# Counts between a node tile's products and a running key maximum, with statistics for four token tiles at once

## The chip, the cores and the metric

The kernel runs on one core of one Trainium2 chip. The metric is device time in microseconds (us) of one execution, inputs and outputs in HBM. Three timed runs of the kernel before gave 5491.90, 5498.62 and 5499.14 us; the median is 5498.62 us.

## The reference, cut to what matters

Two layers of a graph block work on 6250 nodes with 256 features and 200000 edges that are sorted by their target; every edge has one of 8 types.

```python
xn = layernorm(x)
# layer 0: relational mean by (target, type), a linear attention over all nodes, slice attention
cnt  = segment_sum(1, dst * 8 + type)                      # edges per node and type
x    = x + relu(einsum(segment_sum(xn[src], dst*8+type) / max(cnt, 1), W) + xn @ W_root + bias)
k    = softmax(xn @ Wk, axis=nodes)                        # per key column, over all nodes
x   += ((xn @ Wq) @ blockdiag(k.T @ (xn @ Wv))) * sigmoid(gelu(LN(xn) @ Wg1 + bg1) @ Wg2 + bg2) @ Wproj + bproj
x    = x + slice_attention(layernorm(x))
# layer 1: mean over the neighbours, an attention with normalised keys, a mixture of 8 experts
xn   = layernorm(x)
x    = x + xn @ w_self.T + b_self + (segment_sum(xn[src], dst) / max(deg, 1)) @ w_neigh.T + mix(xn)
t    = layernorm(x)
w, e = top_k(softmax(t @ router_w.T), 2); w /= w.sum()
return x + t + sum_over_the_two(w * (gelu(t @ w1[e] + b1[e]) @ w2[e] + b2[e]))
```

The softmax over the nodes needs a number per key column that keeps the exponentials finite. Any such number gives the same result, since it cancels between the weighted sum and its denominator.

## The kernel before, in words

The nodes lie in 49 tiles of 128 rows (the last has 106). Every engine has its own written-out stream of instructions, `sp`, `pool`, `act`, `dve` and `pe`, and runs it in order; there is no scheduler. Semaphores order the engines: `upto(step, n)` names the semaphore and the count that say that `step` has been done n times, and `due` leaves out waits that are trivially met in the first rounds. Between two stages `phase_end` lets all engines wait for each other. Loops that run on the chip hold two tiles in a body and end in a branch on each engine.

Stages by the trace: a setup to about 104 us; the **node pass** to 617.9 us; the **first gather**, with the attention's keys, to about 2588 us (its DMAs run from 625.2 us); the slice attention to about 3060; the **second gather** to 5036; the **token pass** (router) from 5042 to 5175; the experts to the end.

**Node pass.** For tile t, DVE computes mean and variance of the input (L1382, L1385, L1387), POOL the reciprocal root (L895), DVE the normalised tile (L1412). PE transposes it (L1963), ACT copies the transposed tile out of PSUM (L1009), and PE multiplies it with eight relation matrices, as four products of 512 columns in banks 0 to 3 (L2047, two matmuls of 128x512 each, two rows each in the profile). ACT moves each product to SBUF (L1001) before it copies the next transposed tile, and SP stores the products as `y_table`. PE then multiplies the tile with the key weights (L2062), and DVE keeps the column maxima over the tile (L1428); after the last tile they become one row `negmax` (L1435, L2068, L1437). Beside this PE **counts** edges per node and type: for each of a tile's 9 groups of 512 edges DVE writes a one-hot of targets (L1391, 128x512) and one of types (L1391, 128x32), and PE multiplies the two in four small matmuls of 8 columns (L2030) into bank 7, at a column that depends on the data. That column is a register, read from the table `cnt_at` (L591, TENSOR_LOAD). PE counts tile t+1 while it works on tile t: groups 0 to 3 behind the transposes, groups 4 to 8 behind the key product, each lot with its own register load (4 and 5 values).

**First gather.** POOL issues one indirect DMA (L693) for 128 edges after another. A body of the loop takes four groups of edges and, for 49 of the 111 bodies, one tile of the attention's keys: PE adds `negmax` and the key product (L2103, L2105), ACT takes the exponential, and PE accumulates the context in PSUM over all bodies (L2123).

**Token pass.** A pipeline over the 49 tiles: DVE statistics (L1914 to L1918), POOL reciprocal root (L951), DVE three small scales (L1910 to L1912), ACT output rows (L1194) and normalised rows (L1196), PE transposes (L1963), ACT copy (L1201), PE router product (L2382, `c_r`), ACT copy of the 8 logits (L1204). After each batch of tiles DVE ranks the choices and POOL scatters the rows by expert. SP stores the output rows, and issues the loads of the expert weights ahead of all of them.

Of the kernel before, what the change touches and what calls it, by code (L numbers as in the profile page):

```python
# [17 lines left out]
FP32 = mybir.dt.float32  # L18
# [38 lines left out]
BATCH = (8, 8, 8, 8, 8, 6, 3)  # L57
NBT = len(BATCH)
BFIRST = tuple(sum(BATCH[:b]) for b in range(NBT))
BMAX = max(BATCH)  # L60
CAPT = NT + 1
# [9 lines left out]
def build(nc, x, src, dst, etype, gnn0_w, gnn0_root, gnn0_bias, mix_wqkv, mix_wq_t, mix_wproj, mix_bproj,  # L71
# [5 lines left out]
    with ctx:  # L77
# [11 lines left out]
        for steps in (  # L89
                "n0_t n0_xnt n0_xn n0_var n0_rstd n0_init n0_gst n0_gag n0_gmv n0_st n0_ag n0_km n0_km_mm "  # L90
                "n0_y_mm0 n0_y_mm1 n0_y_mm2 n0_y_mm3",
                "m1_k_mm m1_v_mm m1_ek m1_v m1_ctx_mm m1_root m1_ga m1_gate m1_hg m1_hg_t m1_hgt m2_xb m2_g_mm m2_sig m2_pr m2_prt_mm m2_prt m2_f_mm m2_out",
# [5 lines left out]
                "c_st c_ag c_var c_rstd c_x34 c_x4 c_x4_t c_x4t c_r_mm c_r c_small"):  # L98
# [37 lines left out]
        for lane, first, count_, then_ in (  # L136
                ("early_0", "ct_oh", 2 * NT * CPT, "s_t_mm"), ("early_1", "ct_mm", NT * CPT, "s_xt"), ("early_2", "g0_toh", NPR + 3, "s_h_mm"),
                ("early_3", "g0_look_mm", NPR + 2, "s_h"), ("early_4", "g0_wsel", NPR + 1, "s_y_mm"), ("early_5", "g0_wgt", NPR + 1, "s_y"),
                ("early_7", "w0_in", 16 * 9, "w_moe_in"), ("early_8", "gate_w", 4, "s_t"),
                ("early_9", "gate_w_mm", 2, "r_exp"), ("early_a", "gate_b", 1, "r_sel"), ("early_b", "kmax", 1, "r_pos"),  # L140
                ("early_c", "kmax_mm", 1, "r_rank_mm"), ("early_d", "negmax", 1, "r_tiles"), ("early_e", "zerob", 1, "r_count_mm")):
            take_turns(lane, first, count_)
            take_turns(lane, then_, 0)
        for j in range(4):
            take_turns(f"load_{j}" if j < 2 else f"store_c_{j - 2}", f"s_out{j}", 0)
# [150 lines left out]
        kmax = ar.take(NT * KC).rearrange("p (t k) -> p t k", k=KC)  # L296
        kmax1 = ar.take(KC)
        negmax = ar.take(C, FP32, 1)
# [15 lines left out]
        c_oh = [ar.take(GRP * P, BF16).rearrange("p (j n) -> p j n", j=GRP) for _ in range(CPT)]  # L314
        c_toh = [ar.take(GRP * R, BF16).rearrange("p (j n) -> p j n", j=GRP) for _ in range(CPT)]
# [28 lines left out]
        m_ek = ar.take(C)  # L344
        m_v = ar.take(2 * (P + 1))
# [87 lines left out]
        d_t1 = ar.take(4 * C).rearrange("p (j n) -> p j n", j=4)  # L433
        kv_at = ar.at
# [13 lines left out]
        desc8 = ar.take(8)  # L448
        base16 = ar.take(16)
        base3 = ar.take(16, BF16, 3)  # L450
        base_f = ar.take(16, FP32, 3)
        base_p = ar.take(16, BF16, 3)
        upto8 = ar.take(64).rearrange("p (e j) -> p e j", j=8)
# [7 lines left out]
        own_row = ar.take(2)  # L461
        nrdeg = ar.take(NT)
        rdeg2 = ar.take(NT)
# [3 lines left out]
        c_scale = ar.take(NT * 3).rearrange("p (t k) -> p t k", k=3)  # L467
# [20 lines left out]
        c_x34 = [ar.take(C) for _ in range(4)]  # L488
# [3 lines left out]
        s_h = [[ar.take(P) for _ in range(KC)] for _ in range(4)]  # L492
        assert ar.at < after_norm0
# [7 lines left out]
        s_x = [ar.take(XW) for _ in range(SPB)]  # L501
        s_t = [ar.take(C) for _ in range(4)]
        s_y = [ar.take(C) for _ in range(4)]
        ar = Arena(0)
# [33 lines left out]
        def first_tiles():  # L538

            for u in range(NT + 12):  # L540
                yield [u - k if 0 <= u - k < NT else None for k in range(5)], u
# [167 lines left out]
        def _(sp):  # L709
# [106 lines left out]
            sp.dma_start(w1_sb, w1.rearrange("e (k p) n -> p e k n", p=P)).then_inc(sem("w_moe_in"), 16)  # L816
            sp.dma_start(w2_sb, w2.rearrange("e (k p) n -> p e k n", p=P)).then_inc(sem("w_moe_in"), 16)
# [7 lines left out]
            for t in range(NT):  # L825
                sp.wait_ge(*upto("c_x34", t + 1))
                r = rows_of(t)
                sp.dma_start(out[t * P:t * P + r, :], c_x34[t % 4][0:r, :]).then_inc(sem(f"s_out{t % 4}"), 16)
# [26 lines left out]
        def _(pool):  # L855
# [92 lines left out]
            for (t, _, _, _, _), u in first_tiles():  # L948
                if t is not None:
                    pool.wait_ge(*upto("c_var", t + 1))  # L950
                    pool.tensor_tensor(c_rstd[:, t:t + 1], c_veps[:, t:t + 1], mhalf[:, 0:1], ALU.pow).then_inc(sem("c_rstd"), 1)  # L951
                for b_ in range(NBT):
                    if u == BFIRST[b_] + BATCH[b_] + 9:
# [16 lines left out]
            for j in range(4):  # L970
                pool.wait_ge(*upto(f"s_out{j}", 16 * len(range(j, NT, 4))))
# [18 lines left out]
        def _(act):  # L990
# [3 lines left out]
            for t, s, n in skewed(act):  # L994
# [7 lines left out]
                if t[0] is not None:  # L1002
                    t_, s_, n_ = t
                    act.wait_ge(*upto("n0_t", t_ + 1))
                    if due(t_ - 1):
                        act.wait_ge(*upto("n0_km_mm", t_ - 1))
# [27 lines left out]
            for i, m1, m2 in gather_bodies(act):  # L1034
                groups = windows(act, i * BPB + BPB, BPB, grp, G - 1)
                for h in range(BPB):
# [4 lines left out]
                    if m1 is not None and h == 1:  # L1041
                        act.wait_ge(*upto("m1_k_mm", m1 + 1))
                        if due(m1):
                            act.wait_ge(*upto("m1_ctx_mm", m1))
                        act.activation(m_ek, bank[4][:, 0:C], ACT.Exp).then_inc(sem("m1_ek"), 1)
                        act.wait_ge(*upto("m1_v_mm", m1 + 1))
                        alone(act)
                        if not is_last(m1):
                            load_keys(m1 + 1)
                    if m1 is not None and h == 3:  # L1050
# [138 lines left out]
            for (_, _, ta, tb, tc), u in first_tiles():  # L1189
                if ta is not None:  # L1190
                    act.wait_ge(*upto("c_small", 3 * (ta + 1)))
                    if due(ta - 3):
                        act.wait_ge(*upto(f"s_out{ta % 4}", 16 * (ta // 4)))
# [1289 lines left out]
```

## Time and profile before

| what | value |
|---|---|
| median of three timed runs | 5498.62 us (5491.90 to 5499.14) |
| profiled execution, and its span | 5486.26 us, 5484.5 us |
| busy PE / DVE / ACT / POOL | 4069.0 / 2568.0 / 1610.6 / 3415.4 us |
| mean granted TensorE clock | 0.888 of full speed |
| node pass, first to last product start | 110.9 to 598.8 us |
| first gather, first to last indirect DMA | 625.2 to about 2588 us |
| token pass | 5042 to 5175 us |

The span is the time from the first to the last instruction of one profiled execution; a further 1.8 us lie around it. Busy shares are means over stages that have different limits, so each stage is read by itself. PE, DVE, ACT and POOL are TensorE, VectorE, ScalarE and GpSimd; PEld is the weight load of a matmul, PEldq and ACTq are the sequencers of those engines, on which register loads and waits run. Rows of PE are pipelined: the next one starts before the modelled end of the last.

### The profile page before, as it was taken

To read this page: it belongs to the slowest core of one execution; us is meant where nothing else is said; L and a number is where in the kernel's file an instruction comes from. 1 tells how busy PE (TensorE), PEld (TensorE's weight loads), DVE (VectorE), ACT (ScalarE), POOL (GpSimd) and SP (SyncE) were. 2 spreads that over 40 slices of the span, in tenths; PEclk is the share of its full clock that TensorE was granted. 3 is DMA by queue.
4 is the path that set the end of the run, shared out by engine and by line. 5 is a ranking of instruction groups with operands and counts; after the bars stand their busy time and mean duration, and the time that the engine had idled before them with its cause. 6 is when DMAs were issued, how large, how long until landed. Compare 5 with 4: busy or idle time off the path is not lost.

```text
span 5484.5 us, 95070 instructions
## 1 busy us (share of the span) xinstructions
PE 4069.0 (74%) x18582; PEld 2913.6 (53%) x18583; DVE 2568.0 (47%) x8279; ACT 1610.6 (29%) x3841; POOL 3415.4 (62%) x3613
## 2 busy tenths in 40 slices
PE   4999777777777777776899767677766666665678
PEld 2555455556655555554556544455554444443557
DVE  6888655555555556665784322222211111112635
ACT  0222111111210000000223344455544444444534
POOL 0111477777777777777101477777777777775687
PEclk8999899998999889998999899989988888887599
DMA  2333455545455555554224433333333333334466
GB/s 79 133 126 126 130 139 143 140 140 142 143 146 160 160 159 160 161 156 128 84 73 135 132 113 113 112 112 113 112 113 112 113 113 113 114 108 133 128 121 105
DMA packets 398863, 691.25 MB, mean 126 GB/s; under 512 B 96400, under 2 KB 275392, under 8 KB 391796
## 3 DMA queue, kind: packets, MB, share of 16 engines
q0 software_dynamic: 171360, 435.98, 28.9%
q10 hardware_dynamic: 135244, 125.67, 7.9%
q1 hardware_dynamic: 92168, 128.55, 7.4%
q8 instruction: 37, 0.61, 0.0%
q14 instruction: 54, 0.44, 0.0%
HBM read 559.36 MB, written 130.78 MB: 126 GB/s over the span
## 4 chain that ended last, share of the span: by engine, by line
POOL 46%; issue 24%; PE 20%; DMA 5%; DVE 2%; SPq 1%; POOLq 1%; ACT 1%; ACTq 0%; DVEq 0%
POOL arena L693 45%; PE bank L2047 6%; DMA arena<-y_table,arena 3%; PE bank L2225 2%; PE bank L2275 2%; PE bank L2216 2%; PE bank L2030 1%; PE bank L1963 1%; PE bank L2414 1%; DMA out_x<-arena 1%; PE bank L2062 1%; PE bank L2382 1%; PE bank L2423 1%; PE bank L2287 1%; POOL out_x L963 1%
## 5 line engine op out<-in xcount | busy, mean ns | idle before, releaser
L2081 PE MATMUL bank<-arena 128*128 x7040 | 2046.0, 443 | 1076.8 <-SPq L518 843.4
L2081 PEld LDWEIGHTS bank<-arena 128*128 128x128 f32 x7040 | 1479.5, 219 | 1518.6 <-issue 1299.0
L693 POOL DMA_INDIRECT arena<-y_table,arena x1564 | 1492.6, 954 | 485.9 <-issue 462.5
L693 POOL DMA_INDIRECT arena<-z_table,arena x1564 | 1478.8, 946 | 492.3 <-issue 473.0
L1467 DVE TENSOR_TENSOR acc<-acc,bank 128x256 f32 x880 | 367.9, 418 | 1231.7 <-PE bank L2081 1215.2
L1149 ACT ACTIVATE arena<-iota,dl_t 128x128 f32<-128x128 f32 x1768 | 558.6, 387 | 263.1 <-PE bank L2343 260.8
L1511 DVE TENSOR_SCALAR arena<-iota,dl_t,arena 128x128 f32<-128x128 f32 x1764 | 501.0, 363 | 61.0 <-DVE arena L1506 32.9
L1153 ACT ACTIVATE arena<-arena,ones 128x512 f32<-128x512 f32 x442 | 318.9, 722 | 320.2 <-PE bank L2081 282.7
L895 POOL TENSOR_TENSOR arena<-arena,mhalf 128x1 f32<-128x1 f32 x49 | 50.1, 1023 | 510.7 <-DVE arena L1387 510.7
L2047 PE MATMUL bank<-arena 128*128 128x512 f32 x784 | 356.1, 608 | 7.8 <-issue 7.6
L1482 DVE TENSOR_SCALAR arena<-arena,node_at 128x512 bf16<-128x512 uint16 x443 | 163.9, 370 | 303.3 <-DMA arena<-dst_rows 292.7
L1391 DVE TENSOR_TENSOR arena<-iota,dl_t 128x512 bf16<-128x512 f32 x441 | 302.6, 686 | 6.3
L2047 PEld LDWEIGHTS bank<-arena 128*128 128x128 f32 x784 | 147.5, 193 | 178.3 <-issue 178.3
L1001 ACT ACTIVATE arena<-bank 128x512 f32<-128x512 f32 x196 | 117.3, 598 | 368.8 <-PE bank L2047 368.8
L1391 DVE TENSOR_TENSOR arena<-iota,typ_t 128x32 bf16<-128x32 f32 x884 | 175.5, 199 | 106.0 <-issue 98.2
L963 POOL DMA_INDIRECT out_x<-arena x112 | 174.9, 1561 | 62.0 <-issue 42.3
L2090 PEld LDWEIGHTS bank<-rc,arena 128*128 128x128 bf16 x1768 | 110.6, 102 | 166.1 <-issue 117.6
L1497 DVE TENSOR_TENSOR arena<-arena,bank 128x96 f32<-128x96 bf16 x441 | 109.2, 248 | 183.4 <-PE bank L2090 123.2
L1069 ACT ACTIVATE arena<-bank 128x256 f32<-128x256 f32 x49 | 18.9, 385 | 546.5 <-PE bank L2156 546.5
L1963 PE MATMUL bank<-ident,arena 128*128 128x128 f32 x616 | 124.4, 284 | 65.4 <-DMA arena<-xn_by_expert 51.1
L916 POOL TENSOR_TENSOR arena<-arena,mhalf 128x1 f32<-128x1 f32 x49 | 26.9, 549 | 222.0 <-DVE arena L1387 222.0
L2090 PE MATMUL bank<-rc,arena 128*128 x1768 | 115.5, 177 | 66.6 <-DVE arena L1497 50.2
(397 smaller groups left out, 5069.7 us busy)
## 6 DMA issues: line engine op xcount, KB each, us to landing
arena<-dst_rows ACTq DMA_DIRECT2D x444, 128.0 KB
y_table<-arena SPq DMA_DIRECT2D x49, 1024.0 KB
arena<-xn_t ACTq DMA_DIRECT2D x196, 128.0 KB
arena<-y_table,arena POOLq DMA_INDIRECT x1564
arena<-z_table,arena POOLq DMA_INDIRECT x1564
arena<-xn_by_expert SPq DMA_DIRECT2D x112, 129.5 KB, 2.5
xn_t<-arena ACTq DMA_DIRECT2D x98, 128.0 KB, 3.8
slice_weights_t<-arena ACTq DMA_DIRECT2D x49, 256.0 KB, 2.0
```

The source lines that it names most:

```text
L693: pool.indirect_dma_start(out=ring[:, at_:at_ + C], out_offset=None, in_=table, in_offset=bass.IndirectOffsetOnAxis(ap=idx_s[:, k:k + 1], ...
L963: pool.indirect_dma_start(out=out[:, :], out_offset=bass.IndirectOffsetOnAxis(ap=s_x[h].bitcast(I32)[:, C:C + 1], axis=0), in_=s_y[h % 4], ...
L1149: act.activation(sq[:, j, :], iota[:, :], ACT.Square, scale=-1.0, bias=span(dl_t, g * GRP + j, 1)).then_inc(sem("g1_sq"), 1)
L1153: act.activation(oh[h], sq, ACT.Relu, scale=-1.0, bias=ones[:, 0:1]).then_inc(sem("g1_oh"), 1)
L1391: return dve.tensor_tensor(v, iota[:, 0:wide].unsqueeze(1).broadcast_to([P, GRP, wide]), span(values, g * GRP, GRP).unsqueeze(2).broadcast ...
L1467: dve.tensor_tensor(at(acc, w), at(acc, w), bank[h % 2][:, 0:C], ALU.add).then_inc(sem(pre + "_add"), 1)
L1482: dve.tensor_scalar(oht[h], drow[h], col(node_at, g), None, ALU.is_equal).then_inc(sem("g0_oh"), 1)
L1511: dve.tensor_scalar(woh[b_][:, j, :], iota[:, :], span(dl_t, g * GRP + j, 1), wgt[b_][:, j:j + 1], ALU.is_equal, ALU.mult).then_inc(sem("g ...
L1963: last = pe.transpose(dst_[:, P * k:P * k + P], src_[:, P * k:P * k + P], ident[:, :])
L2047: last = mm(bank[b_][:, :], xnt[s_][:, P * k:P * k + P], w_all[:, k, 512 * b_:512 * b_ + 512], start=k == 0, stop=k == KC - 1)
L2081: last = mm(bank[h % 2][:, 0:C], lhs[:, j, :], rows_, start=j == 0, stop=j == GRP - 1)
L2090: last = mm(bank[7][:, 3 * R * j:3 * R * (j + 1)], oht[h][:, P * j:P * j + P], at(rc3, w), start=True, stop=True)
```

## The change

Three places are changed.

In the node pass the key product, its maxima and `negmax` are gone. The counts of tile t stand between the products of tile t itself: two groups behind each of the first three products, three behind the last. The transposes of tile t+1 stand ahead of the last product. One register load of nine values at the start of a tile takes the place of the loads of four and of five. The one-hots have two sets of buffers, and the nine small one-hots of types become one of 128x288.

In the first gather the keys of a tile are made transposed, DVE takes their maxima and a running maximum, ACT takes the exponential with that as bias, PE turns the result back, and the context is taken up in SBUF after each tile, with what was there before scaled down by `m_keep`. The context product moves from quarter 2 of the body to quarter 3.

In the token pass the scales are made for 2, 3, and then always 4 tiles at once; the logits are copied by DVE; the output rows have 8 buffers in place of 4; the expert weights are loaded in 16 pieces of 256 KB between the stores of the output rows; the batches are 8, 8, 8, 7, 6, 5, 4, 3 and no longer 8, 8, 8, 8, 8, 6, 3; and the router's tables are made at the start of the second gather.

```diff
-BATCH = (8, 8, 8, 8, 8, 6, 3)
+BATCH = (8, 8, 8, 7, 6, 5, 4, 3)
+QUAD = (2, 3) + (4,) * 11
...
# sp, token pass
-            sp.dma_start(w1_sb, w1.rearrange("e (k p) n -> p e k n", p=P)).then_inc(sem("w_moe_in"), 16)
-            sp.dma_start(w2_sb, w2.rearrange("e (k p) n -> p e k n", p=P)).then_inc(sem("w_moe_in"), 16)
...
+                if t % 5 == 2 and t // 5 < NE:
+                    sp.dma_start(w1_sb[:, t // 5, :, :], w1[t // 5, :, :].rearrange("(k p) n -> p k n", p=P)).then_inc(sem("w_moe_in"), 16)
+                if t % 5 == 4 and t // 5 < NE:
+                    sp.dma_start(w2_sb[:, t // 5, :, :], w2[t // 5, :, :].rearrange("(k p) n -> p k n", p=P)).then_inc(sem("w_moe_in"), 16)
...
# act, first gather
-                        act.wait_ge(*upto("m1_k_mm", m1 + 1))
+                        act.wait_ge(*upto("m1_gap", m1 + 1))
...
-                        act.activation(m_ek, bank[4][:, 0:C], ACT.Exp).then_inc(sem("m1_ek"), 1)
+                        for k in range(KC):
+                            act.activation(m_ekt[:, P * k:P * k + P], bank[4][:, P * k:P * k + P], ACT.Exp, bias=m_low[:, k:k + 1]).then_inc(sem("m1_ekt"), 1)
+                        act.activation(m_keep, m_gap, ACT.Exp).then_inc(sem("m1_ekt"), 1)
...
+                    if m1 is not None and h == 2:
+                        act.activation(m_ek, bank[6][:, 0:C], ACT.Copy).then_inc(sem("m1_ek"), 1)
# dve, node pass
-                    one_hots(c_oh[k], P, dl_t, g).then_inc(sem("ct_oh"), 1)
-                    one_hots(c_toh[k], R, typ_t, g).then_inc(sem("ct_oh"), 1)
+                    one_hots(c_oh[s][k], P, dl_t, g).then_inc(sem("ct_oh"), 1)
...
# dve, first gather
+                    dve.tensor_reduce(m_red, bank[4][:, 0:C].rearrange("p (k n) -> p k n", k=KC)[:, :, 0:r], AX, ALU.max, negate=True).then_inc(sem("m1_red"), 1)
+                    dve.tensor_tensor(m_low, m_old, m_red, ALU.min).then_inc(sem("m1_low"), 1)
+                    dve.tensor_tensor(m_gap, m_low, m_old, ALU.subtract).then_inc(sem("m1_gap"), 1)
+                    dve.tensor_copy(m_old, m_low).then_inc(sem("m1_old"), 1)
...
+                for k in range(KC):
+                    dve.scalar_tensor_tensor(m_ctx[:, k, :], m_ctx[:, k, :], m_keep[:, k:k + 1], bank[2 + k][:, 0:P + 1],
+                                             ALU.mult, ALU.add).then_inc(sem("m1_acc"), 1)
...
# dve, token pass
+                    if u == QFIRST[q] + QUAD[q] + 1:
+                        dve.wait_ge(*upto("c_rstd", q + 1))
+                        dve.scalar_tensor_tensor(c_shift[:, sl], c_mv[:, sl, 0], -1.0, c_rstd[:, sl], ALU.mult, ALU.mult).then_inc(sem("c_small"), 1)
+                        dve.tensor_tensor(c_both[:, sl], c_rstd[:, sl], rdeg[:, sl], ALU.add).then_inc(sem("c_small"), 1)
...
+                    dve.wait_ge(*upto("c_r_mm", tc + 1))
+                    dve.tensor_copy(logits[:, tc, :], bank[6 + tc % 2][:, 0:8]).then_inc(sem("c_r"), 1)
# pe, node pass
+                ws = windows(pe, t_ * CPT, CPT, cnt_at, (NT - 1) * R)
+                pe.wait_ge(*upto("n0_xnt", t_ + 1))
+                for b_, ks in enumerate(((0, 1), (2, 3), (4, 5), (6, 7, 8))):
...
+                    count(t_, s_, ks, ws)
+                    if b_ == 2 and t[0] is not None:
+                        turn(*t)
```

PE, node pass, before: the end of the first lot of counts, the key product, the second register load and the start of the second lot (bank is PSUM; arena is SBUF; the last number is how often).

```order
L2030 MATMUL bank<-arena 128x8 x4
L2062 MATMUL bank<-arena 128x128 x4
L591 ISA
L591 TENSOR_LOAD cnt_at
L2028 ISA
L2030 ISA
L2030 MATMUL bank<-arena 128x8 x4
```

The load stands behind a lot of counts and a key product, with counts behind it. The same engine in the changed kernel, around the transposes of the next tile (L2004), which stand ahead of the last product (L2093):

```order
L2072 MATMUL bank<-arena 128x8 x4
L2077 REGISTER_ALU
L2004 MATMUL bank<-ident,arena 128x128 x2
L2091 REGISTER_ALU
L2093 MATMUL bank<-arena 128x512 x2
```

The transposes have moved from behind the fourth product to behind the counts of the third. Then, on PE in the changed kernel, the third group of counts (L2072) behind the last product, and what stands between it and the first product of the next tile:

```order
L2069 REGISTER_ALU
L2072 ISA
L2072 MATMUL bank<-arena 128x8 x4
L611 ISA
L611 TENSOR_LOAD cnt_at
L2091 ISA
L2093 MATMUL bank<-arena 128x512 x2
```

The one load of a tile has moved to the border between two tiles, behind the last product and its counts, and the next product stands behind it. On DVE, in the token pass before, the instructions of one tile:

```order
L1910 TENSOR_TENSOR arena<-arena,rdeg 128x1
L1911 TENSOR_SCALAR arena<-arena 128x1
L1912 TENSOR_SCALAR arena<-arena,rdeg 128x1
L1914 BN_STATS arena<-acc 128x6
L1916 BN_AGGR arena<-arena 128x2
L1918 TENSOR_SCALAR arena<-arena 128x1
```

And on DVE in the changed kernel, where the scales of four tiles are made:

```order
L1962 COPY arena<-bank 128x8
L1946 SCALAR_TENSOR_TENSOR arena<-arena 128x4
L1947 TENSOR_TENSOR arena<-arena,rdeg 128x4
L1950 BN_STATS arena<-acc 128x6
L1952 BN_AGGR arena<-arena 128x2
```

The three scales of a tile have become two instructions for four tiles, and the copy of the logits, which waits for PE's router product, stands in DVE's stream ahead of them.

## Rows read from the trace of the kernel before

**Rows 1.** Busy time of each engine in stretches (us; granted clock PEclk).
```profile
core 0: us, PE busy (x) PEld busy (x) DVE busy (x) ACT busy (x) POOL busy (x), PEclk, DMA share, GB/s
122.00:332.00 210.00, 203.25 (x1298) 113.52 (x1296) 185.86 (x547) 56.04 (x105) 33.12 (x42) 1.00 0.36 132
332.00:342.00 10.00, 9.66 (x40) 4.51 (x39) 8.33 (x25) 2.11 (x4) 1.59 (x2) 0.83 0.26 92
...
1400.00:1500.00 100.00, 76.06 (x406) 61.14 (x404) 62.19 (x229) 19.95 (x29) 75.63 (x81) 0.95 0.49 144
```

**Rows 2.** Chain of waits of the node pass: start, length, what (three pieces).
```profile
110.88 8.84 PE bank L2047 x16
122.11 6.98 PE bank L2047 x16
...
332.82 8.82 PE bank L2047 x16
```

**Rows 3.** Timeline of PE in the node pass: start, us, operation, [idle before].
```profile
301.55 1.16 PE L2030 MATMUL bank<-arena 128*128 128x8 bf16 x20 [0.23 <-issue]
302.57 7.13 PE L2047 MATMUL bank<-arena 128*128 128x512 f32 x16
309.53 0.38 PE L1963 MATMUL bank<-ident,arena 128*128 128x128 f32 x2
309.75 0.55 PE L2030 MATMUL bank<-arena 128*128 128x8 bf16 x16
310.15 1.14 PE L2062 MATMUL bank<-arena 128*128 128x128 f32 x8
312.38 1.55 PE L2047 MATMUL bank<-arena 128*128 128x512 f32 x3 [0.34 <-issue]
...
598.78 7.10 PE L2047 MATMUL bank<-arena 128*128 128x512 f32 x16
```

**Rows 4.** Register loads, line L591: duration min/median/max ns, first and last start.
```profile
L591 PEldq TENSOR_LOAD <-cnt_at x98: 336/1005/1247, 104.8 to 596.7; - x98
...
L591 ACTq TENSOR_LOAD <-tile_exp x15: 290/2235/2817, 5175.0 to 5471.5; - x15
```

**Rows 5.** PE's sequencer, lines L591 and L2028, in two short windows.
```profile
L591 PEldq FUSED_REGOPS  x1: 51/51/51, 309.9 to 309.9; - x1
...
L2028 PEldq FUSED_REGOPS  x1: 51/51/51, 307.8 to 307.8; - x1
```

**Rows 6.** Timeline of ACT, first tile and behind the product of 302.57.
```profile
106.87 0.39 ACT L1009 ACTIVATE arena<-bank 128x256 f32<-128x256 f32 x1
...
309.73 0.60 ACT L1001 ACTIVATE arena<-bank 128x512 f32<-128x512 f32 x1 [1.12 <-PE bank L2047]
310.23 0.38 ACT L1009 ACTIVATE arena<-bank 128x256 f32<-128x256 f32 x1
```

**Rows 7.** DVE in the node pass by line and shape: busy, mean ns, idle before.
```profile
L1391 DVE TENSOR_TENSOR arena<-iota,dl_t 128x512 bf16<-128x512 f32 x432 | 296.4, 686 | 6.3
...
L1391 DVE TENSOR_TENSOR arena<-iota,typ_t 128x32 bf16<-128x32 f32 x432 | 89.4, 207 | 0.0
...
L1428 DVE TENSOR_REDUCE arena<-bank 128x256 f32 x46 | 19.5, 425 | 31.7 <-PE bank L2062 31.7
```

**Rows 8.** Timeline of DVE behind the last tile.
```profile
608.51 0.54 DVE L1440 COPY cnt<-bank 128x392 f32<-128x392 f32 x1
```

**Rows 9.** First gather: the page's group of POOL, then PE's waits of 1400:1500.
```profile
L693 POOL DMA_INDIRECT arena<-y_table,arena x1564 | 1492.6, 954 | 485.9 <-issue 462.5
...
PE bank L2081 <- SPq L518: 10.8, 6, 3.8
```

**Rows 10.** Token pass: ACT's waits of 5042:5175 (us in total, times, longest).
```profile
ACT arena L1194 <- DMA out_x<-arena: 17.0, 1, 17.0
```

**Rows 11.** Token pass: timeline of PE.
```profile
5070.36 1.02 PE L2382 MATMUL bank<-arena 128*128 128x8 f32 x4 [17.08 <-ACT arena L1201]
...
5074.39 1.02 PE L2382 MATMUL bank<-arena 128*128 128x8 f32 x4 [0.47 <-ACT arena L1201]
```

More of the change, by code:

```diff
@@ L60 @@
 BMAX = max(BATCH)
+QUAD = (2, 3) + (4,) * 11
+NQ = len(QUAD)
+QFIRST = tuple(sum(QUAD[:q]) for q in range(NQ))
+QUAD_OF = tuple(q for q in range(NQ) for _ in range(QUAD[q]))
+SCALE_AT = []
+for t_ in range(NT):
+    SCALE_AT.append(max([QFIRST[QUAD_OF[t_]] + QUAD[QUAD_OF[t_]] + 1] + [u_ + 1 for u_ in SCALE_AT[-1:]]))
+STEPS = SCALE_AT[-1] + 8
 CAPT = NT + 1
@@ L344, in build @@
         m_ek = ar.take(C)
+        m_ekt = ar.take(C)
+        m_ctx = ar.take(KC * (P + 1)).rearrange("p (k n) -> p k n", k=KC)
+        m_red = ar.take(KC)
+        m_low = ar.take(KC)
+        m_old = ar.take(KC)
+        m_gap = ar.take(KC)
+        m_keep = ar.take(KC)
         m_v = ar.take(2 * (P + 1))
@@ L447, in build @@
         r_den = ar.take(BMAX)
[L448 to L453, printed above, removed]
         r_nti = ar.take(16, I32)
@@ L501, in build @@
         s_x = [ar.take(XW) for _ in range(SPB)]
+        c_x34 = [ar.take(C) for _ in range(8)]
+        ar = Arena(s_at)
         s_t = [ar.take(C) for _ in range(4)]
         s_y = [ar.take(C) for _ in range(4)]
+        assert ar.at <= after_norm0, ar.at
         ar = Arena(0)
@@ L969, in _ @@
                 scatter(t, 1)
-            for j in range(4):
-                pool.wait_ge(*upto(f"s_out{j}", 16 * len(range(j, NT, 4))))
+            for j in range(8):
+                pool.wait_ge(*upto(f"s_out{j}", 16 * len(range(j, NT, 8))))
             for q in range(NSH):
@@ L1201, in _ @@
                     act.activation(c_x4t[tb % 2], bank[4 + tb % 2][:, 0:C], ACT.Copy).then_inc(sem("c_x4t"), 1)
-                if tc is not None:
-                    act.wait_ge(*upto("c_r_mm", tc + 1))
-                    act.activation(logits[:, tc, :], bank[6 + tc % 2][:, 0:8], ACT.Copy).then_inc(sem("c_r"), 1)
                 for b_ in range(NBT):
-                    if u == BFIRST[b_] + BATCH[b_] + 6:
+                    if u == route_at(b_) + 1:
                         act.wait_ge(*upto("r_next", b_ + 1))
@@ L2065, in _, with turn @@
-            pe.wait_ge(*upto("kmax", 1))
+            def turn(t, s, n):
+                pe.wait_ge(*upto("n0_xn", t + 1))
+                if due(t):
+                    pe.wait_ge(*upto("n0_xnt", t))
+                transposes(bank[4], xn[s]).then_inc(sem("n0_t"), 1)
+            for t, s, n in skewed(pe):
+                if s[0] is None:
+                    turn(*t)
+                    continue
+                t_, s_, n_ = s
+                ws = windows(pe, t_ * CPT, CPT, cnt_at, (NT - 1) * R)
+                pe.wait_ge(*upto("n0_xnt", t_ + 1))
+                for b_, ks in enumerate(((0, 1), (2, 3), (4, 5), (6, 7, 8))):
+                    if due(t_):
+                        pe.wait_ge(*upto("n0_y_act", 4 * (t_ - 1) + b_ + 1))
+                    for k in range(KC):
+                        last = mm(bank[b_][:, :], xnt[s_][:, P * k:P * k + P], w_all[:, k, 512 * b_:512 * b_ + 512], start=k == 0, stop=k == KC - 1)
+                    last.then_inc(sem(f"n0_y_mm{b_}"), 1)
+                    count(t_, s_, ks, ws)
+                    if b_ == 2 and t[0] is not None:
+                        turn(*t)
@@ L2066, in _ @@
             pe.wait_ge(*upto("n0_y_act", 4 * NT))
-            for k in range(KC):
-                last = mm(bank[0][0:1, P * k:P * k + P], kmax1[:, k:k + 1], ident[:, :], start=True, stop=True)
-            last.then_inc(sem("kmax_mm"), 1)
             if phase_end(pe):
```

256 lines of the change are left out of this document (124 added, 132 removed).

## The prediction

> **What bounds the kernel now.** I read the busy times by stretch first, then the chain of waits, then the timeline of one tile. In the node pass PE is busy for 203 of 210 us at the full clock, in the first gather for 76 of 100 us while POOL is at 75.63 [rows 1]. So the node pass is PE's own, and the gather is paced by POOL: one DMA of 0.954 us and about 0.30 us of issue behind it, 1564 times [rows 9]. In the token pass one wait stands out: 17.0 us of ACT for a store of output rows [rows 10]. The second gather and the experts keep their work, so the change has three places to act.
>
> **Node pass, a tile before.** From the first to the last product start lie 598.78 - 122.11 = 476.67 us over 47 tiles, 10.14 each [rows 2, 3]. Three of these tiles, the one at 332.82 among them, have products of about 8.8 us and not 7.0, in a stretch whose clock is 0.83, against 1.00 ahead of it [rows 1, 2]; without their 3 x 1.7 us a tile takes 10.03. Inside it stand, from start to start: products 6.96, transposes 0.22, first counts 0.40 (16 at 0.025), key product 0.98 plus up to 0.4 of waiting for the second load, second counts about 1.0, and 0.34 of loop branch in every second tile [rows 3].
>
> **A tile after.** Products 6.96 and transposes 0.22 stay. Six of the nine count groups lie between products: 24 x 0.025 = 0.60. The first row of a product after small work takes 0.10 us longer than its followers: three rows from 312.38 end at 1.55 us, where three at the usual pace of 0.43 with the modelled 0.59 of the last make 1.45 [rows 3]. Three more such entries make 0.30 (bounds 0 and 0.30; I take 0.30, since the row shows it behind counts). What is left is the gap from the end of the last product to the next first one, and two things bound it.
>
> First the transposed tile. ACT evacuates the last product before it copies the next tile: 0.60 from 309.73, then 0.38 from 310.23, done at 310.61, which is 1.08 behind the products' end at 309.53 [rows 3, 6]. With the 0.14 that PE needs from a wait to a matmul (estimated from the 0.23 behind a load, of which a wait and an issue are the parts) the gap is 1.2 us, and the last twelve counts, 0.30, lie in it.
>
> Second the register load. Nine values take 2.24 us on ACT; on PE four take 0.34 at best and 1.0 at the median, five up to 1.25 [rows 4]. Nine at 0.25 are 2.25, and I take that for three tiles of four, a short load for the fourth. It hides only as far as PE's sequencer runs ahead of the array. It does: the wait ahead of a load stands at 309.9, when some 8 of 16 counts and all 8 rows of the key product are still to come, and one at 307.8 with 3 product rows, 2 transposes and 12 counts ahead of it [rows 3, 5]. That is 16 to 17 rows. Behind the last product stand 12 counts, so the load can begin when four or five rows of product and transposes are still to run: about 1.4 us ahead of the products' end. It ends 0.85 behind it, plus 0.23 to the next matmul: 1.1. Where the branch of 0.34 stands ahead of the load as well, 1.4. The mean gap is about 1.25.
>
> Sum: 6.96 + 0.22 + 0.60 + 0.30 + 1.25 = 9.33 us, 0.70 less than 10.03; over 48 tiles -33.6 us. DVE allows it: nine one-hots at 0.686 (6.17), the wide one of types at an estimated 0.42 (288 of 512 columns of the same operation, and a fixed part), and 2.0 of statistics and normalising, less the 0.43 of L1428 that goes [rows 7], are about 8.6 us a tile with the double buffers, below 9.33, though not by much.
>
> At the start the first product comes at 110.88, because tile 0 is counted first. The transposed tile is there at 106.87 + 0.39 = 107.26 [rows 2, 6], so the products can start at about 107.5: -3.3. At the end the key product, its maxima and the row of L1437 no longer precede the copy of the counts at 608.51 [rows 8]; it can follow the last products (598.78 + 7.10 = 605.88 [rows 3]) and 12 counts at about 606.2: -2.3. Together -39.2.
>
> The clock bears on this. The rows show that a long run at 1.00 is broken in three of 47 tiles by a stretch at 0.83, at a cost of 1.7 us each [rows 1, 2]. The tile after has about 0.95 us of continuous idle, against at most 0.23 + 0.34 before. I add one or two stretches, +2; the bounds are 0 and one in every second tile (20 more, +34). The Trainium skill, "TensorE: Matmul & The Clock Gate", Part 1, says that the slow clock is the default and that activity releases it; by it a kernel that idles more is in more danger, which is a rival below. The trace does not refute it.
>
> **First gather.** A body gains on DVE a maximum of 256 columns (0.43, as L1428 [rows 7]), three tiny instructions and two updates of the context, about 1.8 us; on ACT a second exponential, a tiny one and a copy, 0.8; PE exchanges about as much as it loses. POOL's 14 DMAs in a body of some 17.7 us (1564 DMAs at 1.255 over 111 bodies) set the pace, and PE waits for its rows 10.8 us in a hundred, 2.0 a body [rows 9]. The additions lie mostly on engines that are busy 20 and 62 of 100 us [rows 1]. I take +1; the bounds are 0 and the rival below.
>
> **Token pass.** The 17.0 us of waiting ended with the landing of an output store that was queued behind the two big weight loads; with 8 buffers and loads in pieces it goes, and PE's idle of 17.08 ahead of the fourth router product with it; less about 2.5 us that the first tiles wait for scales of two and three tiles at once, the products from 5074.39 on could come 14.6 us earlier [rows 10, 11]. What is late next is DVE: its copy of the logits waits for PE in order, and the scales of four tiles stand behind it and behind the ranking of a batch. No row shows that wait; its bounds are nothing, and all of the 14.6, and I take the middle, 1 us at each of seven borders of batches: -7 (bounds -14 and 0). The experts behind it start earlier by as much. The 16 load pieces go out by tile 39, ten tiles or 20 us ahead of the experts, and hide beside the pass. The tables that move to the start of the second gather are some 13 small instructions of about 0.2; I count them at nothing beside the loads at that start, and 3 us if they are not covered.
>
> **Sum.** -39.2 + 2 + 1 - 7 = -43 us on an execution of 5486.3: 5443. The median of the timed runs lies 12.4 us above that execution, so the forecast for a median is 5498.6 - 43 = 5456 us.
>
> **Rivals.**
> - *The gap is fully packed.* No entry cost, no slower stretches, gap 1.2: 8.98 us a tile, -50 with the ends -56; token pass -14: 5429. For it: the load's lead of 16 rows; against it: the 0.10 that rows 3 show.
> - *The load is late.* If the sequencer gets only the 12 counts ahead, the load begins at the products' end and the gap is about 2.3 in the mean; the tile takes 10.4, +17, less 5.6 at the ends and 7 in the token pass: 5503, no change. Against it: rows 5.
> - *The clock falls.* A half-speed stretch in every second tile: +34 in place of +2: 5488, no change that counts. For it: rows 2 show that it occurs beside short idles; against it: PE's small work before, 2.85 us at a time between products (309.53 to 312.38 [rows 3]), is now cut into pieces.
> - *Slower: the key chain outlasts POOL.* Maximum, exponential, turn, copy and context now follow each other through three engines, and ACT's in-order wait for DVE's running maximum delays the loads of targets queued behind it on ACT's stream. If all 3.6 us (1.8 + 0.8 and some 1.0 of handovers) come serially and PE's slack is 2.0 in the body, each of 49 bodies gets 1.6 longer, +78: 5456 + 78 = 5534. It decides from additions above 2.0 us in series. Against it: the turn comes a quarter of a body, over 4 us, behind the key product.
>
> **How the numbers follow.** Forecast 0.59 (its own range 5438 to 5480), packed 0.14, late load 0.10, clock 0.08, key chain 0.09. 0.2% of 5498.6 are 11 us, about what a measurement of this kernel can tell from no change; faster is below 5488, slower above 5510. Faster: the forecast, the packed case and a part of the clock case, 0.77. Same: the late load and most of the clock case, 0.14. Slower: 0.09. The range 5428 to 5494 leaves the key chain and half of the late load outside.
>
> **What would show it.** Right: product starts 9.2 to 9.5 us apart with idle of about 0.9 only ahead of the first product of a tile; first product near 107.5; POOL still at 75.6 of 100 us in the first gather; the 17 us wait gone. Wrong: idle of over 1.5 us behind `issue` at tile borders (late load); products of 8.8 us in many tiles (clock); PE waiting for DVE's one-hots between products (DVE the bound); POOL below 75 of 100 us in the bodies with keys (key chain).

## The result and the profile after

The changed kernel takes 5436.28 us (median of 4 runs, 5430.03 to 5439.22); the kernel before took 5497.01 us beside it (4 runs, 5491.90 to 5499.14). The ratio is 0.9886, with a 95% interval of 0.9874 to 0.9898: 60.7 us less. The profiled execution took 5435.07 us with a span of 5433.3 us.

The two profiles differ by 51.2 us. By stage, with starts of the products and of the indirect DMAs as borders (negative is shorter; before, the first gather's last DMA starts at 2593.1 us, and not at about 2588):

| stage | before, us | after, us | difference |
|---|---|---|---|
| start to first product | 110.7 | 108.5 | -2.3 |
| first to last tile of the node pass | 488.0 | 446.1 | -41.9 |
| last tile to the first gather's first DMA | 26.4 | 25.0 | -1.4 |
| first gather | 1967.9 | 1972.3 | +4.4 |
| between the gathers | 484.8 | 484.6 | -0.2 |
| second gather | 1954.0 | 1959.3 | +5.3 |
| token pass and experts | 452.6 | 437.5 | -15.1 |

The second gather runs the same body in both kernels, so its 5.3 us need a look. POOL's DMAs by line in the changed kernel (duration min/median/max in ns, first and last start):

```profile
L713 POOL DMA_INDIRECT arena<-y_table,arena x1564: 945/949/1222, 579.6 to 2551.9; - x196
L713 POOL DMA_INDIRECT arena<-z_table,arena x1564: 945/949/1183, 3036.5 to 4995.8; - x196
```

The same rows of an experiment that has this token pass, and the gathers' code of before:

```profile
L709 POOL DMA_INDIRECT arena<-y_table,arena x1564: 942/946/1222, 629.1 to 2599.2; - x196
L709 POOL DMA_INDIRECT arena<-z_table,arena x1564: 942/946/1175, 3085.2 to 5039.3; - x196
```

And of an experiment with the gathers of before, unchanged:

```profile
L693 POOL DMA_INDIRECT arena<-z_table,arena x1564: 942/949/1163, 3123.2 to 5082.3; - x196
```

The median DMA is 946 or 949 ns, whole executions at a time, in kernels with and without the change; 3 ns x 1564 are 4.7 us. Over the changed kernel and the six experiments that have its gather as it is, the first gather took 1966 to 1972 us; over before and the three with before's gather, 1968 to 1975. Among the executions with 946 ns alone it took 1966 to 1969 us with the changed code and 1968 to 1970 with that of before. So the 9.7 us belong to the execution that was profiled, not to the change. Without the gathers the profiles differ by 60.9 us, close to the 60.7 of the timed runs. The timed runs of the kernel before lie 10.8 us above its profiled execution; that their DMAs were the longer ones would fit, but they left no profile, and it is not shown.

A tile of the node pass, on PE after (start, us, operation, idle before it); it answers to [rows 3]:

```profile
288.27 1.96 PE L2093 MATMUL bank<-arena 128*128 128x512 f32 x4
290.07 0.34 PE L2072 MATMUL bank<-arena 128*128 128x8 bf16 x8
290.27 1.96 PE L2093 MATMUL bank<-arena 128*128 128x512 f32 x4
292.07 0.34 PE L2072 MATMUL bank<-arena 128*128 128x8 bf16 x8
292.28 0.42 PE L2004 MATMUL bank<-ident,arena 128*128 128x128 f32 x2
292.54 1.88 PE L2093 MATMUL bank<-arena 128*128 128x512 f32 x4
294.26 0.45 PE L2072 MATMUL bank<-arena 128*128 128x8 bf16 x12
295.47 1.98 PE L2093 MATMUL bank<-arena 128*128 128x512 f32 x4 [0.77 <-ACT arena L1033]
```

A product behind counts takes 1.80 us from its start to the start of what follows, the one behind the transposes 1.72: the entry behind counts costs 0.08. The gap from the end of the products at 294.26 to the next at 295.47 is 1.21 us, and what ends it is ACT's copy L1033, in every tile (us of idle in total, times, longest):

```profile
PE bank L2093 <- ACT arena L1033: 38.6, 48, 1.0
```

ACT, around the same border, evacuates the product and then copies, as it did before [rows 6]; the copy ends at 295.33:

```profile
294.46 0.60 ACT L1025 ACTIVATE arena<-bank 128x512 f32<-128x512 f32 x1 [1.58 <-PE bank L2093]
294.95 0.38 ACT L1033 ACTIVATE arena<-bank 128x256 f32<-128x256 f32 x1
```

Tiles are 9.20 to 9.22 us apart, one in four 9.38 to 9.43. The granted clock of the node pass is 1.00 from 118 us on, where before it fell in three places [rows 1]; DVE is busy 361 of 442 us, and is no bound:

```profile
118.00:560.00 442.00, 403.37 (x2580) 198.70 (x2579) 361.02 (x802) 127.44 (x239) 50.00 (x95) 1.00 0.38 142
```

In the token pass the wait for the store [rows 10] is gone. The last gather DMA is 15.7 us ahead of the first router product before and 15.5 after, and from the last router product to the end are 321.4 and 321.5 us: the whole gain lies between them. What is left there are eight short delays on PE, of 0.2 to 0.9 us; a tile takes 2.02 us otherwise. Here one tile comes half a microsecond late, behind the scales of three tiles:

```profile
5011.32 1.02 PE L2417 MATMUL bank<-arena 128*128 128x8 f32 x4 [0.65 <-ACT arena L1232]
5012.20 0.67 PE L2004 MATMUL bank<-ident,acc 128*128 128x128 f32 x2
5013.34 1.02 PE L2417 MATMUL bank<-arena 128*128 128x8 f32 x4 [0.47 <-ACT arena L1232]
5014.46 0.69 PE L2004 MATMUL bank<-ident,acc 128*128 128x128 f32 x2
5015.86 1.02 PE L2417 MATMUL bank<-arena 128*128 128x8 f32 x4 [0.70 <-ACT arena L1232]
```

### The profile page after: what moved, and what is told of

It is laid out like the page before. It is cut to its first block, busy times and chain, and to the rows that moved or that the text cites. A ratio compares the mean times of both kernels' runs of the same rounds, so it can differ in the third digit from the quotient of the medians.

```text
span 5433.3 us, 94896 instructions
## 1 busy us (share of the span) xinstructions
PE 3995.7 (74%) x18384; PEld 2852.2 (52%) x18385; DVE 2561.7 (47%) x8043; ACT 1642.8 (30%) x3940; POOL 3376.6 (62%) x3577
## 4 chain that ended last, share of the span: by engine, by line
POOL 47%; issue 25%; PE 19%; DMA 5%; DVE 2%; ACT 1%; SPq 1%; POOLq 1%; ACTq 0%; DVEq 0%
POOL arena L713 46%; PE bank L2093 7%; DMA arena<-y_table,arena 2%; PE bank L2260 2%; PE bank L2310 2%; PE bank L2251 2%; PE bank L2004 1%; PE bank L2449 1%; DMA out_x<-arena 1%; PE bank L2417 1%; PE bank L2458 1%; PE bank L2322 1%; POOL out_x L987 1%; PE bank L2072 0%; PE bank L2241 0%
## 5 line engine op out<-in xcount | busy, mean ns | idle before, releaser
L2110 PE MATMUL bank<-arena 128*128 x7040 | 2073.7, 448 | 1098.5 <-SPq L533 888.8
L2093 PE MATMUL bank<-arena 128*128 128x512 f32 x784 | 383.7, 612 | 40.5 <-ACT arena L1033 40.5
L917 POOL TENSOR_TENSOR arena<-arena,mhalf 128x1 f32<-128x1 f32 x49 | 27.3, 557 | 497.6 <-DVE arena L1415 497.6
L1419 DVE TENSOR_TENSOR arena<-iota,dl_t 128x512 bf16<-128x512 f32 x441 | 278.6, 686 | 2.6
L2093 PEld LDWEIGHTS bank<-arena 128*128 128x128 f32 x784 | 133.8, 190 | 139.5 <-issue 94.4
L2004 PE MATMUL bank<-ident,arena 128*128 128x128 f32 x714 | 148.0, 290 | 68.3 <-DMA arena<-xn_by_expert 53.6
L938 POOL TENSOR_TENSOR arena<-arena,mhalf 128x1 f32<-128x1 f32 x49 | 27.0, 551 | 222.3 <-DVE arena L1415 222.3
```

Source lines behind the costliest of these rows:

```text
L1419: return dve.tensor_tensor(v, iota[:, 0:wide].unsqueeze(1).broadcast_to([P, GRP, wide]), span(values, g * GRP, GRP).unsqueeze(2).broadcast ...
L2004: last = pe.transpose(dst_[:, P * k:P * k + P], src_[:, P * k:P * k + P], ident[:, :])
L2093: last = mm(bank[b_][:, :], xnt[s_][:, P * k:P * k + P], w_all[:, k, 512 * b_:512 * b_ + 512], start=k == 0, stop=k == KC - 1)
L2110: last = mm(bank[h % 2][:, 0:C], lhs[:, j, :], rows_, start=j == 0, stop=j == GRP - 1)
```

## The experiments

**The token pass alone**, on the kernel before: all hunks of the token pass, none of the node pass or the first gather.

> The kernel before with the token-pass part of the change alone; the node pass and the first gather are those of before. Theory (the parts add): the token pass gives the 14 us that its trace shows, so about 5483 us against 5497; the node pass keeps 10.14 us a tile. Rival (the earlier node pass moves the token pass too): less than 8 us. The two gathers, 4.4 and 5.3 us longer in the changed kernel's profile, tell a third thing here, where their code is that of before: if they lie at 1968 and 1954 us, the change lengthens them; if they scatter by 4 us or more, it is the execution.

Measured: 5476.04 us against 5489.33, ratio 0.9976 (0.9966 to 0.9985), -13.3 us. The three slow tiles of the node pass are there again, at the same places in the order of tiles (chain of waits: start, length, what; L2062 is the product here):

```profile
335.91 8.82 PE bank L2062 x16
...
418.24 8.77 PE bank L2062 x16
...
540.81 8.83 PE bank L2062 x16
```

The parts add: 13.3 here, and 45.6 of the node pass by the table above, make 58.9 of the 60.7. The slow tiles are no accident of one execution.

**Short register loads.** The count table is padded, so that each load begins on a multiple of 16 bytes.

```diff
-        cnt_at = sb("cnt_at", [1, NT * CPT], I32)
+        cnt_at = sb("cnt_at", [1, NT * 12], I32)
...
-                ws = windows(pe, t_ * CPT, CPT, cnt_at, (NT - 1) * R)
+                ws = windows(pe, t_ * 12, CPT, cnt_at, (NT - 1) * R)
```

> The changed kernel with the table of count columns padded to 12 values a tile, so that every load of nine begins on a multiple of 16 bytes and takes 0.85 us in place of 2.17. Theory (ACT's copy of the transposed tile ends the gap between tiles): only the tile in four that has the loop branch and a long load falls, from 9.41 to 9.20 us: -2.5 us on the node pass. Rival (the register load ends the gap): the three long-load tiles of four lose 0.5 us or more: -18 us or more.

Measured: 5421.48 us in one run; tiles of 9.20 to 9.22 us, all of them. The loads by line, in the changed kernel and then here:

```profile
L611 PEldq TENSOR_LOAD <-cnt_at x48: 841/2166/2186, 117.0 to 552.1; - x48
```

```profile
L611 PEldq TENSOR_LOAD <-cnt_at x47: 837/845/852, 123.7 to 547.5; - x47
```

Three loads in four are 1.3 us shorter and only the tile with the loop branch gained, 2.1 us over 47 tiles. In this kernel, too, all PE waits of the stage are for ACT's copy:

```profile
PE bank L2095 <- ACT arena L1033: 35.9, 47, 0.8
```

The load does not set the gap, except where the branch stands ahead of it. Of the 15 us by which this single run is shorter than the changed kernel, about 2 lie at the start and 9.6 in the two gathers, whose median DMA was 946 ns here and 949 in the changed kernel's profile. So what an edit of the node pass is worth is read from the distance of its tiles.

**The copy on ACT first.** The next transposed tile is copied before the last product is evacuated.

```diff
                     for b_ in range(4):
+                        if b_ == 3 and t[0] is not None:
+                            transposed(*t)
                         act.wait_ge(*upto(f"n0_y_mm{b_}", t_ + 1))
```

> The changed kernel, in which ACT copies the next transposed tile before, not behind, its evacuation of the last product. Theory (ACT's copy ends the gap): the gap of 1.21 us falls to what the register load leaves, about 0.98 in half of the tiles, 1.35 where the loop branch and a long load meet, 0.4 where the load is short: 9.25 us a tile become about 8.93, -15 us. Rival (the load ends the gap): no change.

Measured: 5413.30 us in one run; tiles of 8.30 (short load), 8.88 to 8.98 (long), 9.38 to 9.43 (long, with the branch); 8.88 in the mean of 47, where 8.93 was expected. ACT around one of the long tiles (L1024 is now the copy, L1035 the evacuation), and PE's next product:

```profile
304.19 0.39 ACT L1024 ACTIVATE arena<-bank 128x256 f32<-128x256 f32 x1
305.83 0.60 ACT L1035 ACTIVATE arena<-bank 128x512 f32<-128x512 f32 x1 [1.25 <-PE bank L2099]
```

```profile
307.03 1.98 PE L2099 MATMUL bank<-arena 128*128 128x512 f32 x4 [0.95 <-ACT arena L1035]
```

The copy is done 2.4 us ahead of the product. The view of waits names the evacuation for the idle, but that was done at 306.43. That the load is what is left follows from the tiles with a short load, which have no idle.

**Both**, the early copy and the short loads.

> The changed kernel with both: ACT copies the next transposed tile ahead of its evacuation of the last product, and the count table is padded to 12 values a tile. Theory (with both causes of the gap out of the way the twelve counts fill it, as in the tiles of 8.30 us with a short load): 8.3 us in every tile, 0.95 less than the changed kernel, -45 us: about 5391 against 5436. Rival (another wait, DVE's one-hots, whose work in a tile is about 8.1 us, ends the tile): 8.5 to 8.9 us, -18 to -35 us.

Measured: 5383.06 us (5382.00 to 5384.66, 5 runs), ratio to before 0.9807 (0.9794 to 0.9821), beyond the changed kernel's 0.9886. Every tile takes 8.29 us. PE in stretches:

```profile
118.00:515.00 397.00, 397.00 (x2590) 196.25 (x2589) 369.50 (x803) 128.60 (x239) 60.90 (x95) 1.00 0.42 158
```

PE is never idle from 118 to 515 us; DVE is busy for 93% of the stage. Both causes of the gap are shown, and this version beats both kernels.

**The early copy with another order on PE**: the groups 4 to 8 behind the third product, none behind the last.

```diff
-                for b_, ks in enumerate(((0, 1), (2, 3), (4, 5), (6, 7, 8))):
+                for b_, ks in enumerate(((0, 1), (2, 3), (4, 5, 6, 7, 8), ())):
```

> The changed kernel with the early copy on ACT and, in place of the padded table, another order on PE: five groups of counts behind the third product and none behind the last, so that the register load of the next tile begins a whole product earlier. Theory (the load then hides behind the last product, 1.7 us, and the rows ahead of it): 8.3 to 8.5 us in every tile, -36 to -45 us. Rival (the lead of the sequencer is not counted in rows, the load still shows): 8.9 us, as with the early copy alone.

Measured: 5397.45 us (5393.16 to 5401.69, 5 runs), ratio 0.9832 (0.9819 to 0.9846). Tiles of 8.30 to 9.19 us, 8.66 in the mean of 47: between the two expectations. The order helps less than was expected. The last product and the first of the next tile, in a tile without the loop branch; then counts, transposes and last product of the tile behind it, which has the branch:

```profile
290.18 1.88 PE L2099 MATMUL bank<-arena 128*128 128x512 f32 x4
292.25 1.98 PE L2099 MATMUL bank<-arena 128*128 128x512 f32 x4 [0.19 <-issue]
...
298.08 0.65 PE L2078 MATMUL bank<-arena 128*128 128x8 bf16 x20
298.58 0.42 PE L2010 MATMUL bank<-ident,arena 128*128 128x128 f32 x2
298.83 1.88 PE L2099 MATMUL bank<-arena 128*128 128x512 f32 x4
```

Twenty counts in a row run off in 0.5 us. The load begins at 289.9 in the first of these tiles, 0.2 us ahead of its last product, and at 299.0 in the second, behind the start of it, where the branch takes 0.21 us of the sequencer. It takes 2.16 us, and the last product only some 1.7. In the second tile the sequencer is at the wait ahead of the transposes (298.15) when 17 of the 20 counts have still to start; from there to the load it needs 0.82 us, longer than those counts and the transposes last.

**All counts behind the last product.**

```diff
-                    count(t_, s_, ks, ws)
+                    if b_ == 3:
+                        count(t_, s_, tuple(range(CPT)), ws)
```

> The changed kernel with all nine groups of counts behind the last product, where two, two, two and three stood behind each. Theory on the load (16 to 17 rows of lead): 36 rows stand between the products and the load, so it begins after the products' end and is exposed: a gap of 2.6 to 3.0 us ended by issue, 9.9 to 10.3 us a tile, +30 to +50 us. Theory on the clock (long stretches of small work with an idle end bring the half-speed stretches of before, at 332, 415 and 537 us): some tiles again have products of 8.8 us. Rivals: the lead is not counted in rows, and the gap stays at 1.2; the slow stretches were chance, and none returns.

Measured: 5717.55 us in one run, and tiles of 14 to 16.8 us: the direction of the first theory, but 287 us more in the node pass where 30 to 50 were expected. PE's waits, and the stage in one stretch:

```profile
PE bank L2093 <- issue: 203.0, 48, 5.0
```

```profile
122.00:850.00 728.00, 520.97 (x2551) 250.05 (x2552) 357.05 (x794) 126.59 (x237) 49.50 (x93) 0.78 0.23 85
```

The load is exposed and it also takes longer, 4.30 us in the median against 2.17:

```profile
L611 PEldq TENSOR_LOAD <-cnt_at x48: 2408/4304/4477, 119.3 to 839.5; - x48
```

Why a load takes 2.1 us more here is open. Of the 6.0 us that a tile is longer, 3.4 are idle (203.0 us over 48 tiles, where the changed kernel has 38.6); most of the rest is products at a lower clock. With idles of 4.2 us in the mean of the tiles the granted clock of the stage is 0.78, so this run says nothing on the clock under short idles.

**The key product moved**, in the kernel before, from between the two lots of counts to behind the second product.

> The kernel before with the key product moved from between the two lots of counts to behind the second product; nothing else. Before, and in the run of the token pass alone, the same three tiles (the 22nd, 30th and 42nd interval) have products at half speed for a while and take 11.6 to 11.7 us. Theory (they come from the long stretch of transposes, counts and key product between products, 2.85 to 3.4 us with its idle): with the key product out of it that stretch is about 1.9 to 2.6 us, and no interval is above 11 us: -5 us. Rival (they come from something else in this stage, or from the idle alone, which stays): intervals of 11.6 us remain. The other intervals keep 9.8 to 10.5 us.

Measured: 5536.32 us in one run, 37 more than before beside it. The theory on the clock falls: there are nine intervals above 12 us, not none. The key product had covered DVE, which is now late with a one-hot ahead of the second lot of counts:

```profile
315.95 0.38 PE L1963 MATMUL bank<-ident,arena 128*128 128x128 f32 x2
316.17 0.55 PE L2030 MATMUL bank<-arena 128*128 128x8 bf16 x16
317.59 1.16 PE L2030 MATMUL bank<-arena 128*128 128x8 bf16 x20 [0.88 <-DVE arena L1391]
318.61 5.39 PE L2047 MATMUL bank<-arena 128*128 128x512 f32 x8
```

The products behind this take 5.39 us where they take 3.60 to 3.70 otherwise; the stretch from 318 to 324 has a granted clock of 0.72:

```profile
318.00:324.00 6.00, 6.00 (x25) 2.82 (x23) 5.69 (x18) 0.60 (x1) 0.00 (x0) 0.72 0.54 197
```

**Short loads in the kernel before.** The table is padded as above and nothing else changed.

> The kernel before with the padded table, so that its two loads of a tile take 0.34 and 0.6 us in every tile. The idle of 0.23 ahead of the second lot of counts goes; the key product stays where it is. Theory (waits for the load cost 0.4 us in three tiles of four): intervals of 9.6 and 9.8 us in place of 9.82 to 10.46, about -16 us. On the half-speed tiles: if the idle brings them, none is left; if the length of the small work does, some may remain.

Measured: 5461.57 us in one run beside 5499.11; the node pass ends 26 us earlier, where 16 were expected: 5 are the three slow tiles, which are gone, and the second lot of counts also comes without gaps, in 0.91 us and not 1.16 (intervals of 9.34 and 9.81). The other 11 us can't be placed, since the run of before beside it left no profile. No interval has a slow stretch, while the idle of 0.34 at the branch is still there in every second tile:

```profile
301.46 0.38 PE L1965 MATMUL bank<-ident,arena 128*128 128x128 f32 x2
...
303.06 0.91 PE L2032 MATMUL bank<-arena 128*128 128x8 bf16 x20
304.30 7.13 PE L2049 MATMUL bank<-arena 128*128 128x512 f32 x16 [0.34 <-issue]
```

So, leaving aside the run with 4 us of idle in a tile, slow stretches come only where the long run of small work has idle inside: with 0.23 there and 0.34 at its end three appear in 48 tiles, with up to 0.88 and 0.34 nine, with 0.34 alone none, and none with the changed kernel's 0.77 behind only twelve counts. The length of that run does not sort them: from the transposes to the next product are 2.66 us ahead of the slow products above (315.95 to 318.61), and 2.84 here (301.46 to 304.30), where none is slow. Nor does idle decide alone: in the kernel before the idles return every four tiles, and of the eleven tiles behind the one that has both of them three are slow and eight are not. What decides is not settled, and the two runs are single executions.

**Whole weight loads ahead of the stores**, in the changed kernel.

```diff
+            sp.dma_start(w1_sb, w1.rearrange("e (k p) n -> p e k n", p=P)).then_inc(sem("w_moe_in"), 16)
+            sp.dma_start(w2_sb, w2.rearrange("e (k p) n -> p e k n", p=P)).then_inc(sem("w_moe_in"), 16)
...
-                if t % 5 == 2 and t // 5 < NE:
```

> The changed kernel with the two expert weight matrices loaded whole (2 MB each) ahead of the output stores, as before the change; the eight buffers stay. Theory (the first store lands late because it queues behind the loads, and four more buffers give ACT four more tiles of 2.02 us): a wait of ACT for the store of about 17 - 8 = 9 us, and the last router product 9 us later than in the changed kernel. Rivals: the buffers alone take the wait away (0 us later), or the pieces alone did (15 us later).

Measured: 5439.25 us in one run, whose second gather was 5 us shorter than that of the changed kernel's profile. From the second gather's last DMA to the end are 449.2 us against 437.5. Of these 11.7 us, 7.9 lie between the first and the last router product, where 9 were expected, and 4.0 behind the last, which nothing here explains. ACT's wait is back at half its length, as the queue and four more buffers of 2.02 us had it:

```profile
ACT arena L1223 <- DMA out_x<-arena: 8.5, 1, 8.5
```

Both the pieces and the buffers have a part in the 17 us; pieces with four buffers were not run.

**Twelve more maxima in the key chain**, in the changed kernel.

> The changed kernel with twelve more column maxima of the same 256 columns on DVE, in each of the 49 bodies with keys, ahead of the one that counts; their results are not used. That is 12 x 0.35 to 0.43 = 4.2 to 5.2 us a body, all of it in the chain from the key product to the exponential. Theory (POOL paces the first gather and the chain has slack): the gather keeps 1968 to 1973 us from first to last DMA, at most +10 us. Rival (the slack is the 2.0 us a body that PE waits for its rows): 2.2 to 3.2 us a body come through, +108 to +157 us.

Measured: 5524.29 us in one run; the first gather takes 2063.7 us against 1966 to 1972, some +95. The maxima last 4.06 us a body:

```profile
1004.93 4.06 DVE L1558 TENSOR_REDUCE arena<-bank 128x2 f32<-128x256 f32 x12
```

95 / 49 = 1.9 us of them come through, so 2.1 were slack. PE's waits (700 to 1500 us) and POOL's (650 to 1560) show how the pace changed hands: PE waits for DVE, and POOL for SP's word that a buffer is free. The last line is the like wait of POOL in the changed kernel (650 to 1510):

```profile
PE bank L2122 <- DVE arena L1516: 173.7, 37, 4.8
```

```profile
POOL arena L714 <- SPq L534: 93.9, 63, 5.7
```

```profile
POOL arena L713 <- SPq L533: 5.8, 19, 0.3
```

The theory of at most +10 fell; the rival's slack of 2.0 us was right, but as the slack of the changed kernel, with its own additions already in it. It is the slack of DVE's stream: L1516, for which PE waits, is the gather's own choice of weights, which stands behind the maxima in that stream. No wait of PE for the key chain itself shows in this stretch, so how much slack that chain has by itself is not measured.

## Why the prediction was right, and where its terms were off

The forecast was -43 us and the measurement -60.7; the sign and the chief term held, and the terms' errors lay mostly on one side: 3 us at the tile, 7 at the clock, 8 at the token pass, against 2 at start and end. With 5436 the result lies 2 us under the forecast's own range and nearer to the packed case (5429) than to the forecast (5456). Of that rival's conditions the gap of 1.2, the clock and the token pass held, and the one that sets its tile apart, no entry cost, did not (9.25 us a tile, not 8.98). That the sum still lies in the stated range is owed to its width, not to the terms of the clock and the token pass.

- **The tile after** was the right step: 9.33 us forecast, 9.25 measured (without the first). Its parts came as worked out: a gap of 1.25 forecast, 1.21 measured, ended by ACT's copy, with the load hidden behind it except where the branch adds to it. The early copy and the short loads, one by one and together, show both bounds. An entry into products cost 0.08 and not 0.10. No run takes out the key product alone, so how the 0.78 us a tile divide between its absence and the new places of the counts is not shown.
- **The clock** was the mis-sized step with the wrong sign: +2 forecast, and -5.1 by the three slow tiles of before [rows 2], which went, at 1.7 us each; no new one came. The term counted idle and overlooked where it lay. In the prediction's rival the idle of 0.95 alone was the danger; in the runs slow stretches came with idle inside a long run of small work, and the change cut that run into pieces. That this is why they went is likely by these runs, but what decides stays open. The Trainium skill, "TensorE: Matmul & The Clock Gate", Part 1, names activity as what releases the slow default; the trace does not contradict it, but more idle did not mean a lower clock here: 0.77 us in each tile left it at 1.00.
- **The token pass** was sized at -7 and gave -15.1 in the profile and -13.3 alone. The step that failed is the loss of 1 us at each of seven borders. The logits wait and the scales of four tiles cost about 1.5 us in all, net of the delays that were there before, where the prediction had set 7 and 2.5: from first to last router product 100.4 us against 115.5, when the stall took 16.6. The upper bound of 14 was the better choice; the loss that no row showed should not have been set at the middle.
- **Start and end** were -3.3 and -2.3 forecast, -2.3 and -1.4 measured: the first products came 0.9 us later than the transposed tile's first copy would have let them by the old start, since the transposes themselves came 1.1 us later (105.94 against 104.80). Such a difference is within the scatter: the first product starts at 110.7 to 112.9 us in the four profiles with the start of before, and at 106.5 to 109.7 in the eight with the changed start.
- **The first gather** was +1 and is nothing that can be told from executions of 1966 to 1975 us. The key chain did not outlast POOL; DVE's stream had 2.1 us of slack left in a body.
- **DVE** was rightly no bound in the changed kernel. At 8.29 us a tile it is close to one.

## What to carry to other kernels

Count a border between tiles as two chains, the data's (evacuate, copy, wait, matmul) and the sequencer's (register load, branch), and shorten both: by the pitch of 47 tiles the loads alone gave 2 us, the copy alone 18, both 45. In these runs a register load hid only behind work that was already queued, and small matmuls drained that lead faster than long ones. A store that must free a buffer should not queue behind a load that nobody needs yet.

## What the runs showed of the hardware

- A register load of nine values on PE took 0.84 us when it began on a multiple of 16 bytes and 2.17 us when it did not. Padding the table took 26 us off the node pass of the kernel before, with no other edit; 5 of them are slow tiles that did not appear.
- In the kernel with all counts behind the last product, the same loads took 2.4 to 4.5 us; no run here says why.
- The indirect DMAs had a median of 946 or 949 ns, a whole execution at a time, in the same code (the second gather, 1954 and 1959 us); over 1564 DMAs that is about 5 us a gather, which two single profiles can't tell from an effect of an edit.
